# Attention maxima, denominators and outputs by DMA, unify in two buffer sets, expert outputs added by DMA

### Which function is being tuned?

```python
xd = (x @ W_down).reshape(b, t, h, s)                      # 16 heads of 16 channels
keys    = jnp.einsum('bthk,hik->bthi', xd, tokeys) * scale
queries = jnp.einsum('bthk,hik->bthi', xd, toqueries) * scale
values  = jnp.einsum('bthk,hik->bthi', xd, tovalues)
attn = jax.nn.softmax(jnp.einsum('bqhs,bkhs->bhqk', queries, keys), axis=-1)
out = jnp.einsum('bhqk,bkhs->bqhs', attn, values).reshape(b, t, e) @ W_unify + b_unify
...
x = x + out + ffn0(xn)              # then layer norm; conv, scan and MLP on one branch
...
vals, ids = jax.lax.top_k(logits, 2)                       # 8 experts, capacity 1024 rows
disp = zeros.at[ids, pos].add(rows * keep)
h  = jax.nn.relu(einsum('enc,ech->enh', disp, ew1) + eb1)
eo = einsum('enh,ehc->enc', h, ew2) + eb2
y = eo[ids, pos] * (probs * keep)                          # the sum of both is added to x
```

### What does the change do?

In attention, the maxima go to DRAM as they lie and come back as rows; the lead of the maxima is 24 units. The four parts of the outputs are copied out, two are brought beside the others by DMA and added by GpSimd; sums and denominators are stored in DRAM, and reciprocals are formed for 2048 queries at a time and stored repeated. The twelve operand loads of a pair are issued in four rounds. The values are stored in blocks with the column of ones, and loaded by one DMA. Clearing the rows of the experts moves from unify to attention. Unify loads the transposed outputs and reciprocals, with two sets of buffers, and ScalarE scales the second normalisation. Each row sent to an expert carries its weight and its token; the residual is copied to the output ahead, and each expert's weighted rows are added to it by indirect DMA. The combine phase goes.

```diff
--- before.py
+++ after.py
@@ select_phase
-        VC = [ph.sb(f"values{k}", [P, TC, C]) for k in range(2)]
+        VC = [ph.sb(f"values{k}", [P, HEADS // 2, TC // 2, 2, 32]) for k in range(2)]
...
-                sp.wait_ge(v_copied, 2 * (n + 1))
-                sp.dma_start(v_scratch[:, n * TC:(n + 1) * TC, :], VC[n % 2][:, :, :]).then_inc(v_out[n % 2], 16)
+                for half in range(2):
+                    sp.wait_ge(v_copied, 2 * n + half + 1)
+                    t = n * TC + half * 2
+                    sp.dma_start(v_scratch.rearrange("q p t c -> p q t c")[:, :, t:t + 2, :],
+                                 VC[half][:, :, :, :, :].rearrange("p q j h c -> p q j (h c)")).then_inc(v_out[half], 16)
...
-                if n >= 2:
-                    act.wait_ge(v_out[n % 2], 16 * (n // 2))
+                if n:
+                    act.wait_ge(v_out[half], 16 * n)
                 act.wait_ge(v_ready, 2 * n + half + 1)
-                nc.scalar.copy(VC[n % 2][:, half * 2:half * 2 + 2, :].rearrange("p j c -> p (j c)"), VP[half][:, :])\
-                    .then_inc(v_copied, 1)
-
+                for j in range(2):
+                    copied = nc.scalar.copy(VC[half][:, :, j, :, 0:D], VP[half][:, j * C:(j + 1) * C]
+                                            .rearrange("p (q h d) -> p q h d", h=2, d=D))
+                copied.then_inc(v_copied, 1)
...
@@ attention_phase
-    LEAD = U + 4
+    LEAD = U + 8
+    RECIP_AT = 12
...
+            PARTS = [(h, n, part_q, part_k) for h in range(2) for n, (part_q, part_k) in enumerate(((1, 0), (0, 0), (0, 1)))]
...
+            def load_max_rows(b, c, par, n):
+
+                sp.wait_ge(msplit, 2 * n + 2)
+                sp.dma_start(max_scratch[par], MS[par][:, :, :, :].rearrange("p h e j -> p (h e j)").bitcast(F32))\
+                    .then_inc(max_out, 16)
+                sp.wait_ge(max_out, 16 * (n + 1) + 32)
+                rows = max_scratch[par].rearrange("p (h e j) -> h e j p", h=2, e=2)
                 for h in range(2):
+                    for e in range(2):
+                        row = 64 * h + ROWS + e
+                        sp.dma_start(QOP[b][row:row + 1, c * CH:(c + 1) * CH].bitcast(F32).rearrange("a (j p) -> a j p", p=P),
+                                     rows[h, e].unsqueeze(0), allow_slow_non_contiguous=True)\
+                            .then_inc(mrow_loaded[par], 16)
+
+            def fetch_other_half(g, par):
+                sp.wait_ge(o_copied, g + 1)
                 for h in range(2):
+                    sp.dma_start(OB[64 * h:64 * h + 32, :], O4[par][64 * h + 32:64 * h + 64, :]).then_inc(rows_in, 16)
+
+            def store_outputs(g, par, pair, c):
+                sp.wait_ge(o_done, g + 1)
                 for h in range(2):
+                    sp.dma_start(att_scratch[bass.ds(pair * (2 * D) + h * D, D), c * CH:(c + 1) * CH],
+                                 O4[par][64 * h:64 * h + D, :]).then_inc(att_out[par], 16)
+                    sp.dma_start(den_scratch[bass.ds(pair * 2 + h, 1), c * CH:(c + 1) * CH],
+                                 O4[par][64 * h + D:64 * h + D + 1, :]).then_inc(att_out[par], 16)
+
+            def denominators(pair, half, even, odd):
+
+                sp.wait_ge(att_out[0], 64 * (1 + even))
+                sp.wait_ge(att_out[1], 64 * (1 + odd))
+                for h in range(2):
+                    sp.dma_start(DEN[64 * h:64 * h + 64, :], den_scratch[bass.ds(pair * 2 + h, 1), half * (T // 2):(half + 1) * (T // 2)]
+                                 .rearrange("a (q w) -> (a q) w", w=32)).then_inc(den_in, 16)
+
+            def reciprocals(pair, half, n):
+
+                sp.wait_ge(recip_done, n + 1)
+                for h in range(2):
+                    rows = recip_scratch[bass.ds(pair * (2 * D) + h * D, D), half * (T // 2):(half + 1) * (T // 2)]
+                    sp.dma_start(rows.rearrange("d (q w) -> q d w", w=32),
+                                 RD[64 * h:64 * h + 64, :].unsqueeze(1).to_broadcast([64, D, 32])).then_inc(recip_out, 16)
 
             def body(i, last):
                 for r in range(HALF):
                     g = i * HALF + r
-                    if r == 0:
-                        sp.wait_ge(pv_done, 4 + g * U)
-                        load_pair(2 * i + 1, 1)
-                    if r == NQ and not last:
-                        sp.wait_ge(pv_done, 4 + g * U)
-                        load_pair(2 * i + 2, 0)
+                    p, b, step = 2 * i + 1 + r // NQ, 1 - r // NQ, r % NQ
+                    if not (last and r >= NQ):
+                        if 1 <= step <= 4:
+                            load_operands(p, b, (PARTS[0:1], PARTS[1:3], PARTS[3:4], PARTS[4:6])[step - 1])
+                        if step == 5:
+                            load_values(p, b)
+                    fetch_other_half(g, r % 2)
+                    if r % 4 == 1:
+                        denominators(2 * i + (r + 3) // NQ, ((r + 3) // 4) % 2, i * NQ + (r + 1) // 2, i * NQ + (r - 1) // 2)
+                    if r % 4 == 2:
+                        reciprocals(2 * i + (r + 2) // NQ, ((r + 2) // 4) % 2, 4 * i + r // 4)
                     if not (last and r == HALF - 1):
                         n = r + 1
-                        load_max_rows(n // NQ % 2, n % NQ, n % 2, place(g, "max") + 1)
-
...
+            load_operands(0, 0, PARTS)
+            sp.wait_ge(filled, 1)
+            ones = ONE[:, :].bitcast(F32).unsqueeze(1).to_broadcast([2, T // CH, CH])
+            for b in range(2):
+                for h in range(2):
+                    rows = KOP[b][64 * h + ROWS:64 * h + ROWS + 2, :].bitcast(F32)
+                    sp.dma_start(rows.rearrange("a (n p) -> a n p", p=CH), ones).then_inc(ones_in, 16)
+            load_values(0, 0)
+            sp.wait_ge(filled, 2)
+            sp.dma_start(den_scratch[0:2, 4 * CH:7 * CH], PR[0:2, 12:15, :].rearrange("p a w -> p (a w)"))\
+                .then_inc(ones_in, 16)
+            load_max_rows(0, 0, 0, 0)
             sp.wait_ge(vfilled, 5)
+            rows = DISP.rearrange("(n p r) c -> n p (r c)", p=P, r=4)
+            for n in range(rows.shape[0]):
+                sp.dma_start(rows[n], EMPTY[:, :, :].rearrange("p r c -> p (r c)")).then_inc(cleared, 16)
...
+            def split_max(n, par):
+                pool.wait_ge(neg_ready, n + 1)
+                pool.wait_ge(max_out, 16 * (n + 1))
+                nc.gpsimd.tensor_tensor(MS[par][:, :, 0, :], NEG[:, :, :], ZERO[:, :, :], ALU.add).then_inc(msplit, 1)
+                pool.wait_ge(msplit, 2 * n + 1)
+                nc.gpsimd.tensor_tensor(MS[par][:, :, 1, :], NEG[:, :, :], MS[par][:, :, 0, :].bitcast(F32),
                                         ALU.subtract).then_inc(msplit, 1)
...
+            def sum_halves(g, par):
+
+                pool.wait_ge(rows_in, 32 * (g + 1))
+                pool.wait_ge(o_copied, g + 1)
+                nc.gpsimd.tensor_tensor(O4[par][:, :], O4[par][:, :], OB[:, :], ALU.add).then_inc(o_done, 1)
...
-            def transpose_max(count, par, index, bank):
-                if count is not None:
-                    pe.wait_ge(msplit, count)
-                pe.wait_ge(st_free, index + 1)
-                for j in range(4):
-                    mm = nc.tensor.transpose(ST[bank][0:4, j * P:(j + 1) * P],
-                                             MS[par][:, j, :, :].rearrange("p h x -> p (h x)").bitcast(F32),
-                                             CST[:, IDENT:IDENT + P])
-                mm.then_inc(st_ready, 1)
-
-            def sum_parts(copies, index, bank):
-                pe.wait_ge(o_copied, copies)
-                pe.wait_ge(st_free, index + 1)
-                w = 2 * (D + 1)
-                for j in range(4):
-                    mm = nc.tensor.matmul(ST[bank][:, j * w:(j + 1) * w], O4[:, j * P:(j + 1) * P],
-                                          SUMS[:, :], start=True, stop=True)
-                mm.then_inc(st_ready, 1)
...
-                if u == SUM_AT:
-                    sum_parts(g + 1, place(g, "sum"), slot("sum"))
-                if u == MAX_AT:
-                    transpose_max(None if last and r == HALF - 1 else g + 2, (r + 1) % 2, place(g, "max"), slot("max"))
...
+            def copy_parts(par, stored, units):
+                act.wait_ge(att_out[par], 64 * (1 + stored))
                 act.wait_ge(pv_done, units)
-                nc.scalar.copy(O4[:, :], OP[:, :]).then_inc(o_copied, 1)
+                nc.scalar.copy(O4[par][:, :], OP[:, :]).then_inc(o_copied, 1)
...
+            def recip(n):
+                dve.wait_ge(den_in, 32 * (n + 1))
+                dve.wait_ge(recip_out, 32 * (n + 1))
+                nc.vector.reciprocal(RD[:, :], DEN[:, :]).then_inc(recip_done, 1)
...
+                        if r % 4 == 1 and u == RECIP_AT:
+                            recip(4 * i + r // 4)
...
@@ unify_phase
+        AT = [ph.sb(f"attention_t{k}", [P, KC, CH]) for k in range(2)]
```

(147 more changed lines are left out.)

482 lines of the change are left out of this document (194 added, 288 removed).

### What did one profiled run look like?

How to read it: one execution, slowest core, us unless ns; L and a number is a source line. 1 busy time by engine, 2 the same in 40 slices (tenths; PEclk the granted TensorE clock), 3 DMA queues, 4 the chain that set the end, 5 groups by cost and what they waited for, 6 DMA issues and landing times. The chain is left out here.

```text
span 4408.8 us, 69984 instructions
## 1 busy us (share of the span) xinstructions
PE 3993.6 (91%) x24010; PEld 2060.5 (47%) x24010; DVE 3284.1 (74%) x3640; ACT 2683.2 (61%) x5051; POOL 331.9 (8%) x419
## 2 busy tenths in 40 slices
PE   8794899999999999999999999999996959989991
PEld 6594333333333333333333333333335648878881
DVE  6543788888888888888888888888854656655653
ACT  3462377777777777777777777777775412212220
POOL 0143000000000000000000000000002241000005
PEclk9897699999999999999999999999998979999995
DMA  3501400210030030030030020000002020023214
GB/s 127 180 1 22 46 1 1 25 11 1 2 35 1 1 35 1 1 35 1 1 35 1 1 30 6 1 1 1 1 1 84 5 77 21 14 79 103 81 53 119
DMA packets 157360, 137.38 MB, mean 31 GB/s; under 512 B 93650, under 2 KB 135383, under 8 KB 155520
## 3 DMA queue, kind: packets, MB, share of 16 engines
q1 hardware_dynamic: 150912, 119.69, 12.5%
q0 software_dynamic: 6144, 13.72, 1.0%
HBM read 81.40 MB, written 50.33 MB: 30 GB/s over the span
## 5 line engine op out<-in xcount | busy, mean ns | idle before, releaser
L1126 DVE TENSOR_REDUCE attention_max_parts<-attention_scores_q_sums 128x1 f32<-128x1024 f32 x2048 | 2433.6, 1219 | 390.0 <-PE attention_scores_q_sums L967 388.0
L1084 ACT ACTIVATE attention_probs<-attention_scores_t_sums 128x512 f32<-128x512 f32 x4096 | 2142.6, 601 | 590.0 <-PE attention_scores_t_sums L973 588.2
L973 PE MATMUL attention_scores_t_sums<-attention_q_operand,attention_k_operand 50*128 50x512 f32 x4096 | 1607.9, 462 | 8.6 <-ACT attention_probs L1084 7.9
L967 PE MATMUL attention_scores_q_sums<-attention_k_operand,attention_q_operand 48*128 48x512 f32 x4096 | 1375.8, 444 | 124.6 <-DMA attention_k_operand<-k_scratch 65.0
L967 PEld LDWEIGHTS attention_scores_q_sums<-attention_k_operand,attention_q_operand 48*128 48x128 f32 x4096 | 625.4, 188 | 1242.5 <-DVE attention_max_parts L1126 900.6
L981 PE MATMUL attention_o_psum_sums<-attention_probs,attention_v_heads 128*32 128x512 f32 x8200 | 1096.2, 607 | 2.6 <-ACT attention_o_parts L1070 0.2
L973 PEld LDWEIGHTS attention_scores_t_sums<-attention_q_operand,attention_k_operand 50*128 50x128 f32 x4096 | 667.4, 184 | 310.0 <-ACT attention_probs L1084 304.4
L981 PEld LDWEIGHTS attention_o_psum_sums<-attention_probs,attention_v_heads 128*32 128x32 f32 x8200 | 161.7, 108 | 273.5 <-ACT attention_probs L1084 122.0
L1885 ACT ACTIVATE values<-experts_hidden_sums,experts_b 128x512 f32<-128x512 f32 x128 | 88.2, 689 | 277.9 <-PE experts_hidden_sums L93 265.0
L1679 ACT ACTIVATE mlp_silu<-mlp_gate_sums,mlp_b_gate 128x512 f32<-128x512 f32 x64 | 44.2, 691 | 231.5 <-PE mlp_gate_sums L93 231.5
L941 POOL TENSOR_TENSOR attention<-attention_o_sums,attention_recip_den 128x128 f32 (+1 forms) x65 | 26.1, 402 | 1960.6 <-DVE attention_recip_den L1141 1960.6
(11 more groups left out here) (296 smaller groups left out, 4193.3 us busy)
## 6 DMA issues: line engine op xcount, KB each, us to landing
experts_w_whole<-in_L_ffn_ew SPq DMA_DIRECT2D x16, 1024.0 KB, 5.1
attention_q_operand<-q_scratch SPq DMA_DIRECT2D x48, 256.0 KB, 14.1
attention_k_operand<-k_scratch SPq DMA_DIRECT2D x48, 256.0 KB, 15.7
expert_rows<-unify_zero SPq DMA_DIRECT2D x16, 512.0 KB, 6.0
values<-expert_rows SPq DMA_DIRECT2D x8, 1024.0 KB, 5.9
expert_out<-values SPq DMA_DIRECT2D x16, 512.0 KB, 2.8
q_scratch<-residual SPq DMA_DIRECT2D x24, 256.0 KB, 2.7
k_scratch<-residual SPq DMA_DIRECT2D x24, 256.0 KB, 2.9
```

What stands on the lines that cost most here:

```text
L967: mm = nc.tensor.matmul(*operands[j], start=True, stop=True)
L973: nc.tensor.matmul(ST[bank][:, :], KOP[b][64 * h:64 * h + ROWS + 2, kt * P:(kt + 1) * P], QOP[b][64 * h:64 * h + ROWS + 2, c * CH:(c + 1) ...
L1084: nc.scalar.activation(PR[:, tile, :], ST[bank][:, :], ACT.Exp).then_inc(st_free, 1)
L1126: nc.vector.tensor_reduce(MPART[par][:, u // 4, h, u % 4:u % 4 + 1], SA[h][:, :], AX.X, ALU.max)\
```

### How fast was the old version?

| | us |
|---|---|
| time, median of 3 runs | 4437.08 (4426.83 to 4439.22) |
| time of the profiled execution | 4410.57 |
| its span | 4408.8 |
| TensorE busy | 3993.6 (91%) |
| VectorE busy | 3284.1 (74%) |
| ScalarE busy | 2683.2 (61%) |
| GpSimd busy | 331.9 (8%) |

### Faster or slower?

Faster: a run takes 3.9% less time than it did.

The changed kernel takes 4261.5 us (4256.98 to 4262.15, 4 runs) against 4436.3 us (4426.83 to 4439.22, 4 runs): the ratio is 0.9607, 95% interval 0.9591 to 0.9624, or 174.8 us less. The two profiled executions differ by less, 4408.8 to 4260.4 us, because that of before was a quick one: over all runs of this study the kernel before took between 4409 and 4439 us, at mean granted clocks between 0.955 and 0.942.

The account below looks back on a forecast made before the run. The prediction took TensorE to bound attention, which fills most of the program. Gains of 105 us (rounds), 15 (start), 77 (end) and 12 (unify) made 209 us, from 4437 to 4228 us, range 4185 to 4320.

Parts of the forecast that it names:

- the two large terms: Attention rounds, 105 us gained from TensorE's path, and the end of the program, 77 us gained from the combining stage.
- the term for unify: Unify stage: lost transposes, copy waits and overlapping chunks gain about 25 us, leaving attention costs about 13: 12 us gained.
- The rounds: Attention: removed matmuls and the wait for the row of maxima gain 1.65 us of each 43.75 us round, 105 us.
- The start: Start of attention: operand loads freed from memsets gain 25 us, four more leading units give back 10: 15 us gained.
- maxima that run 24 units ahead instead of 20: Start of attention: four more leading units of about 2.5 us each give back 10 us.
- The end: Combining stage, about 87 us alone: additions run under the next expert, the last four remain at 10 us: 77 us gained.
- the 13 us: Between attention and unify: leaving attention through two DMA round trips and a reload costs about 13 us.
- The overlap: Unify: chunks overlap; with lost transposes and 21 us of waits for their copies, about 25 us gained.
- The strongest way to the other side: Attention: maxima's DRAM trip takes 23 us, not 18; 5 us wait in 63 rounds adds 315, making 4543; slower 0.05.

### Why was the prediction right or wrong?

The main cause of the gain is what was forecast: work taken from TensorE in the rounds of attention (512 queries each), and a combining stage that no longer stands alone at the end. In the traces 62 of the 64 rounds became 109.0 us shorter together, and the stretch behind the last expert matmul 82.7 us shorter. In all 209 us were forecast, and 174.8 measured between the medians, 148.4 between the traces. The total lay within the range because the two large terms were read well, while the term for unify had the wrong sign and a loss at the end of attention was missing. Some luck is in it: the terms were read in an execution of 4410.57 us and taken off a median of 4437, and the medians differ by 26.4 us more than the traces do.

**The rounds: right.** The forecast took TensorE as the engine that paces a round of 43.75 us and counted 1.65 us as gained by the removed matmuls and the wait for the row of maxima. A round fell from 43.67 to 41.92 us, 1.75. Putting eight partial sums and four transposes back as TensorE instructions alone, which nobody reads, made a round 1.60 us longer and the kernel 110.4 us slower. Taking away only the wait for the row of maxima from the kernel before made its rounds 0.56 us shorter. So the matmuls carry most of it; ScalarE's dropped copies carry little.

**The start: right in its two terms, with a third missing.** 25 us were forecast from loads that no longer stand behind memsets, and 10 us given back by maxima that run 24 units ahead instead of 20. The wait for the operands fell by 20.6 us, the lead cost 7.7. Not forecast were 7.8 us in the phases ahead, so 5.1 us came of the 15. ScalarE now waits there 7.3 us in all for stores of the value blocks before it may refill a buffer, which the waits after show and those before do not; whether the 7.8 us come from it was not tried apart.

**The end: right.** 77 us were forecast; 82.7 us came off the end, and the expert stage took 8.0 us more, a net of 74.7. With the gathering and combining put back alone the kernel took 4340.3 us, 78.8 more, and the expert stage went back from 399.9 to 392.7 us. The 8.0 us were not in the forecast; ScalarE's 64 weightings there take 27.3 us, but whether they are the cause was not tried apart.

**Unify: the step that failed.** The forecast said that the stage loses its transposes and waits for their copies "and overlaps chunks, about 25 us", which with 13 us for leaving attention through DRAM made 12 us gained. In place of that the stage became 7.2 us longer, and the way into it 8.9 us: 16.1 us lost. No row stood behind the 13 us; 8.9 were measured in their place. The overlap is what failed: two sets of buffers were taken for it without following the order on each engine. VectorE adds chunk n+1 before it normalises chunk n, GpSimd prepares chunk n+2 only behind that normalisation, and the addition of n+2, which comes next on VectorE, waits for the matmuls of n+2: a closed loop of 11.84 us a chunk. Moving the normalisation ahead of the addition, and nothing else, brought 7.4 us a chunk, a stage of 77.4 instead of 109.1 us, and 4229.4 us in all. That is 24.5 us less than the 101.9 of the kernel before, near the 25 that were forecast; less the 8.9 us on the way in, 15.6 us are gained where 12 were forecast.

**The clock: the term that was missing.** In the trace the last two rounds took 26.6 us more than before. When the score matmuls for the maxima end, TensorE has fewer matmuls a unit; about 11 us later its granted clock went from 1.00 (2.4 GHz) to 0.50 (1.2 GHz) and stayed there to the end of attention. With those matmuls issued up to the end, for nobody, the last rounds took 41.84 and 38.44 us and the kernel 4232.2 us, 29.3 less. The Trainium skill, in "TensorE: Matmul & The Clock Gate" (What's actually happening), says that "the default state is throttled, and activity releases the throttle"; these two traces agree, with 0.50 behind the lighter work and 1.00 with the filled-up units. But the trace of the kernel before kept 1.00 through 54 us of such lighter work, and two kernels with the same attention as the changed one fell later, 14 and 32 us after the last of those matmuls. So with the work filled up no fall came, with the lighter work it mostly did, and what decides whether and when it comes stays open. The lead may have a part: all five traces with lighter work behind a lead of 24 units show the fall, the kernel before with that lead among them (last rounds of 53.7 and 63.3 us), and the single one with a lead of 20 does not.

The kernel before may lose its clock there as well. Its execution of 4437.7 us had a mean granted clock of 0.942, as the traced execution with a lead of 24 units and the fall had, where its executions of about 4411 us had 0.954. An estimate from these means, half the clock for about 100 us, is 0.011 of the span, near the difference of 0.012. No such execution was traced, so this is not shown. If it holds for the runs of 4427 to 4439 us beside the changed kernel, the fall stands on both sides there, and would explain why the medians differ by 26.4 us more than the traces.

**The strongest way to the other side did not come.** A trip of the maxima through DRAM that takes 23 us instead of the available 18 would have made the kernel slower than before. In the trace the four loads of a row are issued within about 8 us after the maxima are done (1028.9 to 1037.0 us), and TensorE has no wait for them in mid-stage.

### What carries over to other kernels?

TensorE, busy through the whole stage here, paid for the small instructions put on it: 1.68 us of them made a round 1.60 us longer. So on such an engine look for transposes and partial sums that a transfer or an idle engine can do. Two sets of buffers brought no overlap until the order on VectorE let them (109.1 against 77.4 us): follow one turn of the loop through all engines, and see whether it closes on itself. And where TensorE's work thins out at the end of a stage, read the granted clock there: here filling up with matmuls that nobody reads was 29.3 us quicker than leaving gaps.

### What did the hardware show that was not expected?

TensorE's clock fell while the engine was still busy 8.84 of 10 us and never idle for longer than 0.46 us, and it stayed at 0.50 to the end of attention though the engine was then busy 9.2 to 9.5 of 10 us; 92 added matmuls made the kernel 29.3 us faster.

A VectorE instruction on 128x4 elements took 1.67 us in unify instead of 0.17: it started while GpSimd's product of 128x1024 ran (3295.02 to 3297.36 us) and ended with it. With the order of the loop changed, its mean fell from 1292 to 197 ns. The Trainium skill's page "SBUF — State Buffer" (SBUF: two separate sides) says that GpSimd and a VectorE instruction that runs in a 2-port mode or has two inputs in SBUF share one pair of ports, which the first comer holds for its whole instruction. The trace agrees, with 1.67 us against 0.17; that this instruction ran in such a mode is not shown. It lay beside the matmuls' wait for the same product, and the next addition on VectorE starts only at 3302.67 us, so it cost the changed kernel little.

An indirect DMA that adds to its rows in DRAM held GpSimd 1.77 us on the mean, against 1.00 us for a gather of as many rows. It lies under the experts, where GpSimd has nothing else to do; whether it has a part in the 8.0 us by which that stage grew was not tried.
